# Cross attention with each head in 32 rows: four-head products as 32-row tiles, exponentials of 1024 columns, unrolled loops

**Profiler page.** One profiled execution on the slowest core, in us unless ns is written; L12 is line 12 of the kernel. 1 busy time (PEld: TensorE's weight loads), 2 busy tenths in 40 slices (PEclk: granted clock), 3 DMA queues, 4 the chain that ended last, 5 costly groups with the idle time before them and its releaser, 6 DMA issues. The chain is left out here.

```text
span 3666.8 us, 68570 instructions
## 1 busy us (share of the span) xinstructions
PE 3244.6 (88%) x20463; PEld 1926.3 (53%) x20466; DVE 2519.5 (69%) x4829; ACT 2193.0 (60%) x4203; POOL 890.6 (24%) x680
## 2 busy tenths in 40 slices
PE   5999999995599999999679975859799999999498
PEld 3555555552355555555356753536455555555266
DVE  6767667675877777777456666757776676677477
ACT  2777667675377777777545542225376777677455
POOL 2222222220222222222031103314222222221032
PEclk8999999997599999999789997869799999999789
DMA  2111111010211111011010002200211111110000
GB/s 65 38 26 35 38 32 38 25 29 7 52 22 38 30 37 37 24 36 28 10 61 1 0 6 69 71 28 1 52 38 39 30 30 38 32 38 15 19 19 12
DMA packets 45120, 113.81 MB, mean 31 GB/s; under 512 B 9072, under 2 KB 28408, under 8 KB 44800
## 3 DMA queue, kind: packets, MB, share of 16 engines
q1 hardware_dynamic: 44800, 109.82, 12.0%
HBM read 49.62 MB, written 1.15 MB: 14 GB/s over the span
## 5 line engine op out<-in xcount | busy, mean ns | idle before, releaser
L732 DVE TENSOR_REDUCE L_partmax<-L_guard 128x1 f32<-128x402 f32 x3072 | 1603.1, 570 | 662.1 <-PE L_guard L530 656.4
L679 ACT ACTIVATE L_probs<-L_score 128x512 f32<-128x512 f32 (+1 forms) x2496 | 1390.6, 600 | 678.1 <-PE L_score L577 596.9
L530 PE MATMUL L_guard<-L_kst,L_qst 128*128 128x402 f32 x3072 | 1170.0, 418 | 39.1 <-issue 22.7
L577 PE MATMUL L_score<-L_qst,L_kst 128*128 128x512 f32 (+1 forms) x2496 | 993.6, 401 | 7.1 <-ACT L_probs L679 6.5
L530 PEld LDWEIGHTS L_guard<-L_kst,L_qst 128*128 128x128 f32 x3072 | 568.5, 193 | 518.1 <-DVE L_partmax L732 411.1
L538 PE MATMUL L_o_ps<-L_probs,L_vx 128*32 128x256 f32 (+1 forms) x9984 | 779.2, 391 | 0.0
L577 PEld LDWEIGHTS L_score<-L_qst,L_kst 128*128 128x128 f32 (+1 forms) x2496 | 461.5, 186 | 86.3 <-ACT L_probs L679 31.6
L538 PEld LDWEIGHTS L_o_ps<-L_probs,L_vx 128*32 128x32 f32 (+1 forms) x9984 | 206.8, 108 | 378.6 <-issue 324.0
L816 POOL CAST L_tqh<-L_tq 32x256 fp32r<-32x256 f32 x93 | 36.4, 391 | 1078.0 <-ACT L_tq L642 574.9
L1429 ACT ACTIVATE e_gated<-e_g_ps 128x512 f32<-128x512 f32 x224 | 133.9, 598 | 261.5 <-PE e_g_ps L1341 261.2
L1496 DVE TENSOR_TENSOR e_hid<-e_gated,e_l_ps 128x512 f32<-128x512 f32 x224 | 154.2, 688 | 149.9 <-PE e_l_ps L1341 142.4
(11 more groups left out here) (350 smaller groups left out, 3354.3 us busy)
## 6 DMA issues: line engine op xcount, KB each, us to landing
L_kst<-L_khigh SPq DMA_DIRECT2D x192, 200.1 KB
L_ctxT<-in_ctxT SPq DMA_DIRECT2D x24, 800.5 KB, 5.0
L_kst<-L_klow SPq DMA_DIRECT2D x96, 200.1 KB
w_ctxT<-in_ctxT SPq DMA_DIRECT2D x8, 800.5 KB
e_w_stage<-in_L_experts SPq DMA_DIRECT2D x8, 768.0 KB, 4.3
w_ctxn<-in_ctx SPq DMA_DIRECT2D x8, 768.0 KB
e_w_stage<-in_L_experts SPq DMA_DIRECT2D x8, 384.0 KB, 4.8
L_kst<-delta_split SPq DMA_DIRECT2D x96, 12.5 KB
```

The lines of the kernel that those rows point to most:

```text
L530: nc.tensor.matmul(guard_ps[place % BANKS][:, 0:RUN], qst[g][:, j, q * P:(q + 1) * P], kst[g][:, RUNS[run]:RUNS[run] + RUN], start=True, s ...
L577: nc.tensor.matmul(score_ps[place % BANKS][0:chunk_rows(c), :], kst[g][:, keys(c)], qst[g][:, 2 * pair:2 * pair + 2, :].rearrange("p j q - ...
L679: nc.scalar.activation(probs[(2 * g + u) % PROBS][0:n, :], score_ps[(g * UNITS + u) % BANKS][0:n, :], ACT.Exp, scale=float(DK) ** -0.5).th ...
L732: nc.vector.tensor_reduce(partmax[:, q, j, run:run + 1], guard_ps[(g * GUARD_TILES + k) % BANKS][:, 0:RUN], axis=AX.X, op=ALU.max)\
```

**Starting point.**

| | before |
|---|---|
| median of 3 runs (lowest to highest) | 3676.26 us (3675.27 to 3679.03) |
| span of the profiled execution | 3666.8 us |
| TensorE matmul busy | 3244.6 us (88%), 20463 instructions |
| VectorE busy | 2519.5 us (69%) |
| ScalarE busy | 2193.0 us (60%) |
| GpSimd busy | 890.6 us (24%) |
| mean granted TensorE clock | 0.926 of full speed |
| the same from 50 to 870 us (layer 0's attention) | 0.98 |

**Task.**

```
q = heads(x_normed @ Wq.T + bq); k = heads(ctx @ Wk.T + bk); v = heads(ctx @ Wv.T + bv)   # 16 heads x 8
s = (q @ k.T * tau[b] + delta[b]) / sqrt(8)                                               # 256 x 1601 for each head
x = x + (softmax(s) @ v) joined over heads @ Wo.T + bo
```

**Change tried.** The rows of the four heads are laid out anew: head j of a group has the 32 partitions from 32j on, 27 of them used (8 high, 8 low and 8 high rows, two rows for `delta`, one for the maximum). A product of one head now reads 27 rows of `kst` and of the query operand `qg` or `qs`, where it read all 128 with a mask; so `qst` and its masks are gone. Scores of two heads are made by two products into two PSUM banks. A score buffer is 1024 columns (two buffers), and one exponential takes two heads and two chunks. The values of two chunks are multiplied in one group, seven a step. The maximum is added to the queries by one VectorE instruction where ScalarE had four. The projections go through the score buffers, transposes and the output product through the guard banks, and `side` is gone. The key operand is no longer copied within SBUF: the parts are written to a stack in DRAM and read back, and the setup fills that stack's rows of `delta` and ones. All loops over batches are unrolled.

```diff
-UNITS = KC * 2
-LAG = 5
-PROBS = 8
-BANKS = 3
+PERIODS = 7
+UNITS = 2 * PERIODS
+PROBS = 6
+GBANKS = 3
...
+ROWS_USED = 3 * DK + 3
...
+GUARD_SHARE = [5, 5, 5, 4, 4, 4, 5]
+AHEAD = GUARD_SHARE[-1]
...
+def guards_in(s, i):
+    if i == PERIODS - 1:
+        return s + 2, 0, AHEAD
+    start = AHEAD + sum(GUARD_SHARE[:i])
+    return s + 1, start, start + GUARD_SHARE[i]
...
+            for r in range(3 * DK + 2, 32):
+                sp.dma_start(stack[:, :, r, :], ones[:, :]).then_inc(m["rows_out"], 16)
+            sp.wait_ge(summed, 2)
+            for r, half in ((3 * DK, high), (3 * DK + 1, low)):
+                sp.dma_start(stack[:, :, r, :], half[:, None, :].bitcast(F32).to_broadcast([B, H, L])).then_inc(m["rows_out"], 16)
...
-        qst = [sb(f"qst{g}", [P, J, S], F32R) for g in range(G)]
-        tq = [sb(f"tq{i}", [3 * ROWS, S]) for i in range(2)]
-        tqh = sb("tqh", [3 * ROWS, S], F32R)
+        tq = [sb(f"tq{i}", [P, S]) for i in range(2)]
+        tqh, tqm = sb("tqh", [P, S], F32R), sb("tqm", [P, S])
+        qg = [sb(f"qg{i}", [P, S], F32R) for i in range(2)]
+        qs = [sb(f"qs{i}", [P, S], F32R) for i in range(2)]
...
-        probs = [sb(f"probs{i}", [P, 2 * S]) for i in range(PROBS)]
+        probs = [sb(f"probs{i}", [P, 2, 2, S]) for i in range(PROBS)]
...
+        score_ps = [psum(f"score{i}", [P, 1024]) for i in range(2)]
+        guard_ps = [psum(f"guard{i}", [P, 512]) for i in range(GBANKS)]
         o_ps = psum("o_ps", [P, 512])
...
+            def write_stacks(b):
+                sp.wait_ge(klow_ready, b + 1)
+                for part, half in enumerate((khigh, klow, khigh)):
+                    sp.dma_start(stack[b, :, part * DK:(part + 1) * DK, :], half[:, :].bitcast(F32)).then_inc(stack_out, 16)
 
             def fill_stack(b, g):
-                rows = slice(g * ROWS, (g + 1) * ROWS)
-                for r, part in enumerate((khigh, klow, khigh)):
-                    sp.dma_start(kst[g][r * ROWS:(r + 1) * ROWS, :].bitcast(F32), part[rows, :].bitcast(F32)).then_inc(kst_in[g], 16)
...
+                sp.dma_start(kst[g][:, :].bitcast(F32),
+                             stack[b, g * J:(g + 1) * J, :, :].rearrange("j r l -> (j r) l")).then_inc(kst_in[g], 16)
...
-            def guard(s, g, k):
-                j, q, run = k // (len(RUNS) * QT), k // len(RUNS) % QT, k % len(RUNS)
-                place = g * GUARD_TILES + k
-                if not (isinstance(s, int) and s == 0 and place < BANKS):
-                    pe.wait_ge(guard_reduced, freed(s * GUARD_TILES + k, place, G * GUARD_TILES))
-                nc.tensor.matmul(guard_ps[place % BANKS][:, 0:RUN], qst[g][:, j, q * P:(q + 1) * P],
-                                 kst[g][:, RUNS[run]:RUNS[run] + RUN], start=True, stop=True).then_inc(guard_scored, 1)
...
+            def guard(s, k):
+                b, g = divmod(s, G)
+                if k == 0:
+                    pe.wait_ge(kst_in[g], 16 * b + 16)
+                    pe.wait_ge(qg_ready, s + 1)
+                r, run, q = k % J, k // J % len(RUNS), k // J // len(RUNS)
+                n = GUARD_RING[s, k]
+                ps = guard_bank(n)
+                nc.tensor.matmul(ps[:, 0:RUN], qg[s % 2][head(r), q * P:(q + 1) * P],
+                                 kst[g][head(r), RUNS[run]:RUNS[run] + RUN], start=True, stop=True).then_inc(guard_filled, 1)
+            def scores(s, i, pair, half):
+                n = SCORE_RING[s, 2 * i + pair]
+                if i == 0 and pair == 0 and half == 0:
+                    pe.wait_ge(guard_taken, GUARD_RING[s, "R"] + 1)
+                ps = score_bank(n) if half == 0 else score_ps[n % 2]
+                c = 2 * i + half
+                for h in range(2):
+                    last = nc.tensor.matmul(ps[0:chunk_rows(c), 512 * h + half * S:512 * h + (half + 1) * S],
+                                            kst[s % G][head(2 * pair + h), keys(c)], qs[s % 2][head(2 * pair + h), :], start=True, stop=True)
+                if half == 1 or c == KC - 1:
+                    last.then_inc(score_filled, 1)
+            def values(s, i):
+                g = s % G
+                if i == 0:
+                    pe.wait_ge(vx_ready, s + 1)
+                    if s > 0:
+                        pe.wait_ge(o_taken, s)
+                pe.wait_ge(score_taken, SCORE_RING[s, 2 * i + 1] + 1)
+                for c in range(2 * i, min(2 * i + 2, KC)):
+                    rows = chunk_rows(c)
+                    for j in range(J):
+                        place = (s * UNITS + 2 * i + j // 2) % PROBS
+                        last = nc.tensor.matmul(o_ps[32 * j:32 * j + 32, 0:S], vx[0:rows, g * J + j, c, :],
+                                                probs[place][0:rows, j % 2, c % 2, :], start=c == 0, stop=c == KC - 1)
+                last.then_inc(pv_done, 1)
...
+                guard(1, k)
+            for s in range(STEPS):
+                b, g = divmod(s, G)
+                for i in range(PERIODS):
+                    to, first, past = guards_in(s, i)
+                    ks = list(range(first, past)) if to < STEPS else []
+                    scores(s, i, 0, 0)
+                    for k in ks[0:1]:
+                        guard(to, k)
+                    if i < PERIODS - 1:
+                        scores(s, i, 0, 1)
+                    for k in ks[1:2]:
+                        guard(to, k)
+                    if i == PERIODS - 1 and s + 1 < STEPS:
+                        turn_max(s + 1, GUARD_RING[s + 1, "R"])
+                    scores(s, i, 1, 0)
+                    for k in ks[2:3]:
+                        guard(to, k)
+                    if i < PERIODS - 1:
+                        scores(s, i, 1, 1)
+                    for name in side_items(s, i):
+                        n = SCORE_RING[s, name]
+                        if name == "Q":
+                            queries(s + 2, n)
+                        elif name == "AT":
+                            turn_att(b - 1, n)
+                        else:
+                            keys_or_values(name, b + 1, n)
+                    if i > 0:
+                        values(s, i - 1)
+                    elif s > 0:
+                        values(s - 1, PERIODS - 1)
+                    for k in ks[3:]:
+                        guard(to, k)
+                    for name in late_items(s, i):
+                        if name == "T":
+                            turn_output(s - 1, GUARD_RING[s, "T"])
+                        else:
+                            project_out(b - 1, GUARD_RING[s, "WO"])
...
-            def shift(b, g, half):
-                for j in range(J // 2 * half, J // 2 * (half + 1)):
-                    last = nc.scalar.activation(qst[(g + 1) % G][96:128, j, :], side[96:128, 0:S], ACT.Identity, scale=m["shiftmask"][96:128, j:j + 1])
-                last.then_inc(shift_ready, 1)
...
+            def exponentials(s, i, pair):
+                unit = s * UNITS + 2 * i + pair
+                n = SCORE_RING[s, 2 * i + pair]
+                act.wait_ge(score_filled, n + 1)
+                if unit >= PROBS:
+                    act.wait_ge(pv_done, (unit - PROBS) // 2 + 1)
+                rows, wide = (P, 2 * S) if i < PERIODS - 1 else (LAST, S)
+                nc.scalar.activation(probs[unit % PROBS][0:rows, :, :, :].rearrange("p h c q -> p h (c q)")[:, :, 0:wide],
+                                     score_ps[n % 2][0:rows, :].rearrange("p (h w) -> p h w", h=2)[:, :, 0:wide],
+                                     ACT.Exp, scale=float(DK) ** -0.5).then_inc(score_taken, 1)
...
+            def shift(s):
+                n = GUARD_RING[s, "R"]
+                dve.wait_ge(guard_filled, n + 1)
+                if s >= 2:
+                    dve.wait_ge(score_filled, last_score(s - 2))
+                dve.wait_ge(qg_ready, s + 1)
+                nc.vector.tensor_tensor(qs[s % 2][:, :], bank(n)[:, 0:S], qg[s % 2][:, :].bitcast(F32), ALU.add).then_inc(guard_taken, 1)
...
-                nc.gpsimd.tensor_tensor(qst[g2][96:128, :, :], m["ident"][96:128, None, 0:1].to_broadcast([32, J, S]),
-                                        m["restmask"][96:128, 1:2, None].to_broadcast([32, J, S]), ALU.add).then_inc(qst_ready, 1)
-                pool.wait_ge(qst_ready, 2 * s2 + 1)
-                nc.gpsimd.tensor_tensor(qst[g2][0:3 * ROWS, :, :], tq[g2 % 2][:, None, :].to_broadcast([3 * ROWS, J, S]),
-                                        m["qmask"][0:3 * ROWS, :, None].to_broadcast([3 * ROWS, J, S]), ALU.mult).then_inc(qst_ready, 1)
...
+                nc.gpsimd.tensor_copy(tqh[:, :], x[:, :]).then_inc(tq_step, 1)
+                pool.wait_ge(tq_step, 2 * s + 1)
+                nc.gpsimd.tensor_scalar(tqm[:, :], tqh[:, :].bitcast(F32), m["low_rows"][:, 0:1], None, ALU.mult).then_inc(tq_step, 1)
+                pool.wait_ge(tq_step, 2 * s + 2)
+                if s >= 2:
```

(227 more changed lines are left out.)

531 lines of the change are left out of this document (199 added, 332 removed), and 4 rows, old and new, of the table SIDE.

**After the run.** New time over old: 1.119, so slower.

| | before | after |
|---|---|---|
| median (lowest to highest) | 3675.77 us (3671.16 to 3679.03) | 4111.4 us (4098.26 to 4131.59) |
| ratio, with its 95% interval | | 1.119 (1.1157 to 1.1224) |
| span of the profiled execution | 3666.8 us | 4104.1 us |
| mean granted TensorE clock | 0.926 | 0.741 |

The kernel became 436 us slower. Executions of one kernel differ with the clock that they are granted; where they lie more than 1.5% apart, the ratios in this document compare only those within 1.5% of the fastest. These lines are from the page of the kernel after: its span, busy time by engine, and then, in 40 equal slices, the busy share of TensorE and its granted clock in tenths.

What follows compares the result with a forecast made beforehand. TensorE was taken to set the pace in the cross attentions; 5 us less in each of 96 steps gave 3676 - 480 + 60 = 3256 us. Predicted 3260 us, between 3070 and 3530, with 0.80 for faster.

Steps and rivals of the forecast that it cites:

- I expect TensorE at 17 to 19 us: Cross-attention step: TensorE's predicted time after the change, nearly balanced with VectorE (17.5 us) and ScalarE (16 or 17).
- an overlap that no row priced: Cross attentions: neighbouring guard and score products, on different 32 rows and banks, can run beside one another; no separate size.
- at most 1.04 each: ScalarE in a step: one exponential of 1024 columns should take at most 1.04 us, keeping exponentials near 13.5 us.
- 20.5 us a step: Cross attentions: predicted step with three engines nearly balanced; 5 us saved times 96 steps, or 480 us.
- the 25.5 that it read from one stretch: Old kernel's cross-attention step: 753 guard reductions at 32 a step are 23.5 steps in 600 us.
- 1.2 from the values: TensorE in a step: values in seven groups instead of thirteen, saving some 1.2 us.
- short buffer rings: Cross-attention step: short rings keep the three engines from overlapping fully, so 20.5 us against TensorE's 17 to 19.
- The price of the start: First step of each layer waits for key stacks through DRAM and setup's rows: 20 us a layer, 60 us subtracted from the gain.
- The way to the other side: 32-row products do not overlap, 26 additional ones a step cost 0.1 us or more each: about 3850 us; slower had 0.17.

**Why the prediction was wrong.**

The forecast was a faster kernel, 3260 us; it became slower, 4111 us against 3676.

**The main cause.** The change makes the guard and score products on 27 rows of the array instead of 128, and with that TensorE's granted clock in the cross attentions fell from 0.99 to 0.72 on average, going back and forth between its two levels. With the products put back on 128 rows (each then sums four heads) and nothing else undone, the changed kernel took 3710 us at a clock of 1.00 in the attentions: 401 of the 436 us. The opposite edit, reading 32 of 128 rows in the old kernel, made that kernel take 5288 us at a mean clock of 0.61, with TensorE busy the whole time of the attentions.

**The step that failed** is "I expect TensorE at 17 to 19 us" a step. It rested on an overlap that no row priced, and it was taken at the old kernel's clock, as if less work on the array left that clock alone. The low level also nearly doubles what was not changed: sixteen value instructions take 1.94 us at half clock and 1.07 at full, six such groups and one of eight a step, and meanwhile VectorE gets no guard tile. A step with the value projections takes 26.9 us in the changed kernel at a clock of 0.94, and the one that ran at 0.50 throughout took 38.9:

```profile
2964.51:3003.37 38.86, 36.27 (x220) 20.26 (x220) 17.29 (x37) 16.15 (x21) 3.07 (x4) 0.50 0.32 106
```

The columns are the window, its length, busy time (and instructions) of TensorE's products and weight loads, VectorE, ScalarE and GpSimd, the granted clock, DMA share and GB/s.

The Trainium skill, in "TensorE: Matmul & The Clock Gate", Part 1, says that a monitor sets the clock by how busy the engine has recently been. The profile's busy time does not tell that here: it was 100% in the old kernel on 32 rows, at a clock of 0.5 to 0.6, and 96% at 1.00 in the changed kernel on 128 rows. The same page (its table "Why this matters for your kernels") advises to slice small contractions into distinct row groups so that they run concurrently; the trace agrees that they do, and shows what it cost in the clock here.

**What was right.** Products on different rows do run beside one another: half of the neighbouring guard and score products start within 20 ns of each other, and at half clock a step without key or value projections takes 31.9 us, against 39.0 with all products put on the first head's rows, where none do. VectorE's reductions stayed at about 0.5 us in a row, two exponentials of 1024 columns take 2.00 us (at most 1.04 each was foreseen), and four ScalarE shifts of 0.46 us became one VectorE addition of 0.41.

**The forecast would have failed at full clock too.** It wanted 20.5 us a step, 5 less than the 25.5 that it read from one stretch; the mean step before was 24.9. At half clock or at full, a step of the changed kernel consists of seven periods, each with its exponentials and value products. Added up from the periods that ran at full clock (the fourth one of steps without key or value projections scaled from half clock), a step comes to about 27 us with the key projections, 26 with the value projections and 21.6 with neither. That is an estimate of 23.7 us on average, and of nearly 3600 us for the kernel, and it puts 5.6 us a step on the clock. With the products on 128 rows, where nothing overlaps, the mean is 25.1: 22.8 in steps without projections, 27.6 and 28.4 in those with them. So by this estimate the overlap is worth little more than 1 us a step at full clock, where the forecast needed almost 4, beside 1.2 from the values. It held that short buffer rings would cost only 1.5 to 3.5 us over TensorE's own work. But the two engines wait for each other: VectorE, busy 17.3 us of a step, waited for guard tiles for 241 of 600 us, and TensorE stood for 36 of them before guard products, waiting for VectorE's reductions. That the projections, which now pass through the two score buffers, make the longer steps is read from these lengths and was not tried.

**The price of the start was put at nearly twice what it was.** 20 us a layer for the key stacks were foreseen, 60 in all; it was 32 us, in the first layer only, 18 of them a longer wait for loads that are issued behind the setup's rows.

**The way to the other side** that was named, 3850 us from products that fail to overlap and 26 more of them a step at 0.1 us each, had the direction and not the cause: they do overlap, and the clock fell.

**What to carry to other kernels.**

When a change leaves TensorE fewer rows of the array to work on, do not carry the old clock into the sum: price the engine at both levels, and look at the granted clock before the busy shares. Reading all 128 rows, as the masked old operand did, cost no time here (2.86 us a period against 2.85 on one head's 27 rows, both at full clock) and kept the full clock; packing small products pays only if what is saved survives the lower clock. After such a change, put the row count back alone as the first experiment, since that one edit tells the array's clock from the order of the work.

**What the runs showed of the hardware.**

The granted clock fell with the number of rows, not with TensorE's busy time: in the same program it was 0.926, 0.763 and 0.611 as means over the profiled execution for 128, 64 and 32 rows. A mask did not change this. With masked rows (the old kernel, three quarters of the query operand's rows zero for each head) and without (the changed kernel on 128 rows) most steps stood at 1.00; with the mask on 32 rows and without it on 27 rows of one head the steps had 0.56 and 0.61 on average.

The level changes within a batch. Steps with projections on 128 rows held 0.94 in a batch whose next two steps, with 27-row products, the values and little else, had 0.50 and 0.60. It does not follow the row count from moment to moment: in the fourth steps of all 21 batches that another one follows, the last three of the seven periods stood at full clock, with the same kinds of products as the first three, which stood at half in 20 of the 21. In one of them, in layer 0, the clock rose at 445.58 us, after a query projection on 128 rows from 442.02 and a group of values from 443.17; the third steps have both as well, and their clock rose in one of 21. What raises it was not tried. Adding 30 products of 128 rows to each step raised the clock of the steps only from 0.72 to 0.78, and the kernel got slower.
